# Third-order products of a factorization network: one block-diagonal matmul per step replaced by sixteen 32x32 squares of the array

**Trace summary.** The page is one execution under the profiler, slowest core; times in us unless marked ns, Lnnn a source line. Parts: engine busy times, 40 slices in busy tenths (PEclk is TensorE's granted clock), DMA queues, the critical chain, the costliest instruction groups (busy, mean ns, idle before and its releaser), DMA issues.

```text
span 497.7 us, 12855 instructions
## 1 busy us (share of the span) xinstructions
PE 467.3 (94%) x4720; PEld 445.7 (90%) x4720; DVE 374.9 (75%) x1323; ACT 199.3 (40%) x521; POOL 332.5 (67%) x328
## 2 busy tenths in 40 slices
PE   2994888889999999999999999999999999999997
PEld 1553887879999999999999999999999999999995
DVE  5989999689969797886959595968869595849000
ACT  7648523404334252424242433425242424243432
POOL 6878877777777777777777777777777777500000
PEclk9997989999999999999999999999999999999999
DMA  7511020012121202011121111120201112100000
GB/s 262 197 22 44 13 59 15 13 25 51 23 52 18 56 14 58 13 41 32 25 47 23 49 22 50 18 54 12 60 13 31 41 25 47 22 6 12 7 8 0
DMA packets 22043, 19.64 MB, mean 39 GB/s; under 512 B 7080, under 2 KB 18800, under 8 KB 22016
## 3 DMA queue, kind: packets, MB, share of 16 engines
q1 hardware_dynamic: 11776, 14.04, 8.9%
q0 software_dynamic: 10240, 5.26, 7.3%
HBM read 16.23 MB, written 0.01 MB: 33 GB/s over the span
## 4 chain that ended last, share of the span: by engine, by line
PE 87%; DVE 9%; DMA 1%; issue 1%; ACT 1%; SPq 0%; DVEq 0%; ACTq 0%
PE acc_first L783 22%; PE acc_z L809 18%; PE acc_second L792 15%; PE acc_look L708 6%; PE acc_mlp L869 6%; PE acc_z L818 4%; PE acc_mlp L860 4%; PE acc_mlp L861 3%; DVE late L463 3%; PE acc_mlp L875 2%; PE acc_mlp L734 1%; DMA weights<-in_L_rec_W 1%; DVE pairs L634 1%; DVE diag L631 1%; DVE pairs L650 1%; PE acc_z L837 1%
## 5 line engine op out<-in xcount | busy, mean ns | idle before, releaser
L401 POOL DMA_INDIRECT rows<-in_tbl,ids_all x320 | 331.6, 1036 | 99.3 <-issue 97.2
L783 PE MATMUL acc_first<-diag,pairs 128*127 128x108 f32 x1024 | 139.1, 279 | 9.6 <-DVE pairs L650 9.6
L783 PEld LDWEIGHTS acc_first<-diag,pairs 128*127 128x127 f32 x1024 | 124.7, 193 | 13.9 <-DVE pairs L650 8.0
L792 PE MATMUL acc_second<-diag,pairs 128*89 128x92 f32 x1024 | 102.6, 244 | 0.0
L809 PE MATMUL acc_z<-trip,weights 127*128 127x128 f32 x832 | 98.0, 276 | 1.2 <-ACT weights L975 0.8
L1016 ACT COPY trip<-acc_first 127x432 f32<-127x432 f32 x128 | 66.4, 519 | 80.7 <-PE acc_first L783 78.4
L809 PEld LDWEIGHTS acc_z<-trip,weights 127*128 127x128 f32 x832 | 95.3, 192 | 1.5 <-ACT weights L975 1.0
L792 PEld LDWEIGHTS acc_second<-diag,pairs 128*89 128x89 f32 x1024 | 93.7, 159 | 0.0
L631 DVE COPY diag<-raw 32x416 f32<-32x416 f32 x128 | 71.2, 557 | 26.8 <-PE acc_second L792 23.5
L634 DVE TENSOR_TENSOR pairs<-raw 128x288 f32<-128x288 f32 (+8 forms) x288 | 71.3, 321 | 0.0
L650 DVE TENSOR_TENSOR pairs<-raw 128x288 f32<-128x288 f32 x128 | 56.0, 449 | 0.0
(11 more groups left out here) (101 smaller groups left out, 421.4 us busy)
## 6 DMA issues: line engine op xcount, KB each, us to landing
ids_int<-in_ids_small SPq DMA_DIRECT2D x17, 384.0 KB, 3.6
rows<-in_tbl,ids_all POOLq DMA_INDIRECT x320
gram<-trip SPq DMA_DIRECT2D x112, 8.5 KB
trip<-trip SPq DMA_DIRECT2D x90, 18.0 KB
weights<-in_L_rec_W SPq DMA_DIRECT2D x2, 512.0 KB, 10.1
top<-in_W_top SPq DMA_DIRECT2D x2, 512.0 KB, 10.3
pairs<-in_rows_small SPq DMA_DIRECT2D x1, 800.0 KB, 8.3
trip<-trip SPq DMA_DIRECT2D x32, 8.5 KB
```

Of the source, the lines that this page charges most:

```text
L401: nc.gpsimd.indirect_dma_start(out=rows[t % 2][:, EMB * f:EMB * (f + 1)], out_offset=None, in_=tables[f], in_offset=bass.IndirectOffsetOnA ...
L783: ins = nc.tensor.matmul(acc_first[n % 2][0:FIRST, FIELDS1 * G * x:FIELDS1 * G * (x + 1)], pairs[half % 2][:, t, 0:FIRST], diag[half % 2][ ...
L792: ins = nc.tensor.matmul(acc_second[n % 2][0:SECOND, SECOND_FIELDS * G * x:SECOND_FIELDS * G * (x + 1)], pairs[half % 2][:, t, FIRST:COLS] ...
```

**Starting point.**

| what | before |
|---|---|
| median of 3 runs | 498.77 us (498.52 to 499.18) |
| the profiled execution | 499.86 us |
| its span on the core | 497.7 us |
| TensorE matmul busy | 467.3 us (94%), 4720 records |
| TensorE weight load busy | 445.7 us (90%) |
| VectorE busy | 374.9 us (75%) |
| GpSimd busy | 332.5 us (67%) |
| ScalarE busy | 199.3 us (40%) |
| chain that ended last | PE 87%, DVE 9% of the span |

**Task.**

```
# 2048 tokens, 26 embedding fields of 32 numbers each, two "compressed interaction" layers
e  = stack([tbl_f[ids[:, f]] for f in range(26)], axis=1)          # (2048, 26, 32)
x1 = einsum('bik,bjk,hij->bhk', e,  e, W1) + b1                    # h = 128
x2 = einsum('bik,bjk,hij->bhk', x1, e, W2) + b2                    # h = 128
z  = sum(concat([x1, x2], axis=1), axis=-1)                        # sum over k: (2048, 256)
h  = relu(concat([z, dense_ctx], axis=1) @ W_top1 + b_top1)        # 272 -> 512
h  = relu(h @ W_top2 + b_top2)                                     # 512 -> 256
y  = h @ W_top3                                                    # 256 -> 1
```

**Modification.** The block-diagonal matrix and its copies on VectorE go. A token's fields (26 and a column of ones, 27 columns) become weights of one 32x32 square of the array: the token's 32 partitions choose the square's rows, and the pair columns, now in four quarters of 52, stream through; quarter j writes to output partitions 32j and following, token g to PSUM bank g. That makes 16 matmuls of 32x27 weights and 52 columns for each step in place of two over the whole array. ScalarE empties the four banks after each quarter of a tile (8 steps), in 16 copies of 416 columns, as many copies as before. The sums of a tile become 34 + 6 + 3 matmuls, and they are made during the next tile, between its quarters; the MLP moves back by one tile more. Raw fields and triples are double-buffered.

```diff
-            def triple_banks(i, n):
-                half, s = divmod(n, BANKS_PER_HALF)
-                if s == 0:
-                    pe.wait_ge(half_ready, i * (HALVES * HALF_STEPS) + HALF_STEPS * (half + 1))
-                wait_for(pe, triples_copied, i * (2 * BANKS_PER_BLOCK) + 2 * (n - 1) - 1)
-                for x in range(BANK_STEPS):
-                    t = BANK_STEPS * s + x
-                    ins = nc.tensor.matmul(
-                        acc_first[n % 2][0:FIRST, FIELDS1 * G * x:FIELDS1 * G * (x + 1)],
-                        pairs[half % 2][:, t, 0:FIRST],
-                        diag[half % 2][:, t, :, :].rearrange("p j g -> p (j g)"), start=True, stop=True)
-                ins.then_inc(triples_done, 1)
...
+            def await_squares(i, n):
+                half, s = divmod(n, 2)
+                if s == 0:
                     pe.wait_ge(half_ready, i * (HALVES * HALF_STEPS) + HALF_STEPS * (half + 1))
+                wait_for(pe, triples_copied, i * (QUARTERS_PER_BLOCK * G) + G * n)
+
+            def squares(i, n):
+                half, s = divmod(n, 2)
+                for x in range(QUARTER):
+                    t = QUARTER * s + x
+                    for j in range(G):
+                        for g in range(G):
+                            lanes = slice(EMB * g, EMB * (g + 1))
+                            ins = nc.tensor.matmul(
+                                acc_triple[g][SQUARE * j:SQUARE * j + FIELDS1, SLOTS * x:SLOTS * (x + 1)],
+                                raw[n // QUARTERS % 2][lanes, QUARTER * (n % QUARTERS) + x, :],
+                                pairs[half % 2][lanes, t, SLOTS * j:SLOTS * (j + 1)], start=True, stop=True)
                 ins.then_inc(triples_done, 1)
+            def full_product():
+                nc.tensor.matmul(acc_triple[0][:, SLOTS * QUARTER:512], identity[:, :],
+                                 identity[:, 0:512 - SLOTS * QUARTER], start=True, stop=True)
...
-                for j in range(lo, hi):
-                    nc.tensor.matmul(acc_z[:, cols], weights1[0:FIRST, j, :], trip1[0:FIRST, j, cols],
-                                     start=(j == 0), stop=False)
+                for s in range(lo, hi):
+                    nc.tensor.matmul(acc_z[:, cols], weights[:, s, :], trip[q % 2][:, s, :],
+                                     start=(s == 0), stop=False)
...
+            def tile(i, q, look=True, more=True):
+                for n in range(QUARTERS):
+                    squares(i, QUARTERS * q + n)
+                    for r in RESULTS_AFTER[n]:
+                        mlp_result(i, q - 2, r)
                     if look and n in (LOOK8_AFTER, LOOK10_AFTER):
                         look_up(i, q, 2, int(n == LOOK10_AFTER))
+                    following = (i, QUARTERS * q + n + 1)
+                    if n < QUARTERS - 1:
+                        sum_triples(i, q - 1, SUMS_BY[n], SUMS_BY[n + 1] - 1)
+                        await_squares(*following)
+                        sum_triples(i, q - 1, SUMS_BY[n + 1] - 1, SUMS_BY[n + 1])
+                    else:
                         sum_cross(i, q - 1)
+                        sum_pairs(i, q - 1, following if more else None)
...
# VectorE, for each half tile
-                    for g in range(G):
-                        lanes = slice(EMB * g, EMB * (g + 1))
-                        nc.vector.tensor_copy(diag[half % 2][lanes, :, 0:FIELDS, g], x[lanes]).then_inc(half_ready, 1)
...
# ScalarE, for each quarter of a tile
+                for g in range(G):
+                    at = EMB * g + QUARTER * m
+                    nc.scalar.copy(trip[q % 2][:, :, at:at + QUARTER],
+                                   acc_triple[g][:, 0:SLOTS * QUARTER].rearrange("p (t s) -> p s t", s=SLOTS)
+                                   ).then_inc(triples_copied, 1)
```

More of the change, by code:

```diff
@@ L22 @@
 HALVES = 2 * TILES_PER_BLOCK
[L23 to L26, removed]
+QUARTERS = 4
+QUARTER = STEPS // QUARTERS
+QUARTERS_PER_BLOCK = TILES_PER_BLOCK * QUARTERS
 ROWS8, ROWS10 = 1000, 1250
@@ L48 @@
 assert NB_ == NC and NA == 8
[L51 to L59, removed]
 ONE = FIELDS
 FIELDS1 = FIELDS + 1
-SECOND_FROM = 4
-SECOND_FIELDS = FIELDS1 - SECOND_FROM
-KEPT = NC + 1
+ROW_OF = {A0: 10, B0: 18, C0: 0}
+ONE_ROW = 9
+TOP_ROWS = NC + 1
+WITHIN_Q = 34
+CROSS_A = NA // G
+CROSS_Q = CROSS_A * NB_
+SLOTS = WITHIN_Q + CROSS_Q
+COLS = G * SLOTS
+LONG_AT = {9: 0, 8: 9, 7: 17, 6: 24, 4: 30}
+SHORT_AT = {5: 0, 3: 5, 2: 8, 1: 10}
+A_AT = {8: (2, 11), 7: (2, 19), 5: (2, 26), 3: (2, 31), 6: (3, 21), 4: (3, 27), 2: (3, 31), 1: (3, 33)}
+RAW_Q, RAW_AT = 3, 11
+ONES_Q, ONES_AT = 3, 20
 ROW_B = NA * FIELDS
@@ L72 @@
 W = PAIRS + 1
[L76 to L91, removed]
+FOLD = 3
+CROSS_SUMS = CROSS_Q // FOLD
+MIXED = NA + NB_
+ONE_ROWS = 2 * SLOTS
+GRAM_FIELDS = (14, 1, 2)
+GRAM_ROWS = (GRAM_FIELDS[0] * NC, ONE_ROWS + GRAM_FIELDS[1] * NC, ONE_ROWS + GRAM_FIELDS[2] * NC)
+GRAMS = len(GRAM_FIELDS)
+assert sum(GRAM_FIELDS) == MIXED and max(GRAM_ROWS) <= P
+SUMS = WITHIN_Q + CROSS_SUMS
+WEIGHTS = SUMS + GRAMS
+SQUARE = P // G
+WIDE_WITHIN = SQUARE * G * WITHIN_Q
+WIDE_CROSS = SQUARE * G * CROSS_SUMS
 DENSE_PAIRS = [(a, b) for a in range(SPLITS) for b in range(SPLITS) if a + b < 2 * SPLITS - 2]
@@ L117, in build @@
         rows = [sb(f"rows{i}", [P, FIELDS * EMB]) for i in range(2)]
-        raw = sb("raw", [P, STEPS, FIELDS])
+        raw = [sb(f"raw{i}", [P, STEPS, FIELDS1]) for i in range(2)]
         sums_flat = sb("sums", [P, FIELDS1 * W])
@@ L172, in build @@
         zero_one = sb("zero_one", [P, 2])
[L175 to L185, removed]
+        wide = sb("wide", [P, WIDE_WITHIN + WIDE_CROSS + GRAMS * P])
+        z = wide[:, 0:2 * BLOCK].rearrange("p (m n) -> p m n", n=BLOCK)
+        hid1 = wide[:, 2 * BLOCK:6 * BLOCK].rearrange("p (m n) -> p m n", n=BLOCK)
+        hid2 = wide[:, 6 * BLOCK:8 * BLOCK].rearrange("p (m n) -> p m n", n=BLOCK)
+        wide_blocks = wide[:, 0:WIDE_WITHIN].rearrange("p (s j f) -> p s j f", j=G, f=SQUARE)
+        wide_within = wide_blocks.rearrange("p s j f -> p f j s")
+        wide_rest = wide[:, WIDE_WITHIN:WIDE_WITHIN + WIDE_CROSS + GRAMS * P]
+        wide_cross = wide_rest[:, 0:WIDE_CROSS].rearrange("p (u j r) -> p r j u", j=G, r=SQUARE)
+        wide_gram = wide_rest[:, WIDE_CROSS:WIDE_CROSS + GRAMS * P].rearrange("p (m r) -> p m r", r=P)
+        w1_rows = wide_rest[:, 0:FIELDS * FIELDS]
+        w2_t = weights[:, 0:FIELDS, :]
         dense_t = sb("dense_t", [P, TOKENS], BF16)
@@ L242, in build @@
         look_added = sem("look_added")
-        gram_ready = sem("gram_ready")
-        folded = sem("folded")
+        gram_ready = [sem(f"gram_ready{i}") for i in range(2)]
+        folded = [sem(f"folded{i}") for i in range(2)]
         z_done = sem("z_done")
@@ L252, in build @@
         dense_jobs = [range(t, t + 4) for t in range(0, TILES, 4)]
-        wide1_jobs = [range(j, min(j + 4, FIELDS1)) for j in range(0, FIELDS1, 4)]
-        wide2_jobs = [range(j, min(j + 4, SLOTS)) for j in range(0, SLOTS, 4)]
+        wide1_jobs = [range(j, min(j + 4, WITHIN_Q)) for j in range(0, WITHIN_Q, 4)]
+        wide2_jobs = [range(j, min(j + 4, WEIGHTS)) for j in range(WITHIN_Q, WEIGHTS, 4)]
         SUMS_FROM = 0
@@ L259, in build @@
         JOBS = WIDE2_FROM + len(wide2_jobs)
[L265 to L274, removed]
+        RESULTS_AFTER = ((0, 1), (2, 3), (4, 5), (6,))
+        SUMS_BY = (0, 12, 23, WITHIN_Q)
+        LOOK8_AFTER, LOOK10_AFTER = 1, 2
+        IDS_AFTER = 1
+        WIDE_CLEARS = 4
         ONEHOTS = PER8 + PER10
@@ L281, in build, with place, within_at, gram_at @@
         OWN_COPIES = 2 * (NA + NB_ + NC)
-        PIECES = 4
+        PIECES = G
         TENS_BY = (4, 6, 8, 9, 10)
         assert NA // 2 + PIECES == PER8 and TENS_BY[-1] == PER10
-        HALF_STEPS = G + 1 + NB_ + NA + PIECES
-        def pair_column(l0, d):
-            return OFF_A[d] if l0 == A0 else OFF_BC[d] + (NC - d) * (l0 == C0)
+        HALF_STEPS = 1 + NB_ + NA + PIECES
+        def place(l0, d):
+            if l0 == A0:
+                return A_AT[NA - d]
+            n = NB_ - d
+            if n in LONG_AT:
+                return int(l0 == B0), LONG_AT[n]
+            return 2 + int(l0 == B0), SHORT_AT[n]
+        def within_at(l0, d, c0, num, n):
+            j, s = place(l0, d)
+            row = ROW_OF[c0]
+            return wide_within[:, row:row + num, j, s:s + n]
+        def gram_at(j, s, n):
+            at = SLOTS * (j % 2) + s
+            return wide_gram[:, 1 + j // 2:2 + j // 2, at:at + n]
         def pair_run(c0, num, row, wid, n, d):
@@ L363, in _ @@
                 cols = columns(t)
[L365 to L376, removed]
+                sp.wait_ge(triples_copied, QUARTERS * G * (t + 1))
+                parts = trip[t % 2]
+                for j in range(G):
+                    for n in range(1, FOLD):
+                        at = SQUARE * j + TOP_ROWS * n
```

(168 more changed lines are left out.)

187 lines of the change are left out of this document (79 added, 108 removed).

**Outcome.** The kernel now needs 58.4% more time.

The changed kernel takes 790.73 us (median of four runs) against 498.81 us: 1.584 times as long, interval 1.581 to 1.587. The forecast was 475 us, with a range of 430 to 540. The median holds one run of 809.38 us that the ratio leaves out as disturbed.

The account below looks back on a forecast made before the run. TensorE was taken to bound the loop: 12.2 - 8.2 - 1.8 - 0.5 = 1.7 us a tile saved, 27 us over sixteen, less perhaps 3 for longer preparation and end, giving 475 us, range 430 to 540.

Parts of the forecast that it names:

- TensorE sets the time: In the loop, TensorE is busy for all of a 100 us stretch, so only its own time per tile counts.
- The block-diagonal products removed are worth 12.2 us a tile: On TensorE, eight groups of four steps, 1.53 us each, go: about 12.2 us a tile saved.
- The 8.2 us a tile for the squares: On TensorE, 512 small products, 1024 records, are added a tile, with several squares at work at once: 8.2 us.
- The sums grow by 1.8 us a tile: A tile's sums on TensorE grow from 35 to 43 matmuls at 0.23 us: plus 1.8 us.
- The 0.5 us a tile for four switches: On TensorE, switches between squares and the whole array add 0.5 us a tile.
- strongest rival: Only the four row groups overlap: a tile's squares cost 11.5 us, the kernel about 525 us; no chance of its own.
- the granted clock stay at 1.00: TensorE's granted clock, 1.00 in the 100 us loop stretch before, gets no term for a change in the sum.
- The worse rival: The squares' weight loads go one after another, 24 ns each, 24 us a tile, some 720 us; chance one in ten.

**Why the prediction was wrong.**

The main cause is the number of TensorE instructions. A tile's triples took 64 fp32 products over the whole array before, 256 instructions (a weight load and a matmul, each twice for fp32); in squares they take 512 products, 2,048 instructions. The kernel took 790.7 us in place of 498.8. With the same instructions and half the columns in each square it took 821.3 us; with the same products in half the instructions (operands cut to bf16) it took 553.1 us, and the squares went from 368 to 147 us.

The instructions cost in two ways. First, TensorE waits for its own code. The profile's instruction queue moved 162 packets of 16 KB against 14 before, about one for every 256 TensorE instructions. The two-tile loop body of some 1,250 instructions was fetched once and stayed (no packet starts between 155.4 and 437.7 us); that of some 4,900 is fetched again in each turn. TensorE stood idle for 144.6 us at the squares, and 85 gaps between its starts, 164 us, end 1.0 to 1.75 us after such a packet landed; in the kernel before none does. With the squares in a short loop, so that the body stayed loaded, the kernel took 707.0 us, and 812.3 us with the same products written out: ending the fetches is worth 105 us, net of what the short loop costs. The packets alone would outlast the kernel before: at 3.5 to 4.1 us from one to the next, 162 of them take some 570 to 660 us (an estimate from those distances; single packets start closer, 3.0 us apart at the least in this kernel, and no run shows what pace a long row of them can keep).

Second, the short loops that ended the fetches, or most of them, were slow in another way. With one step of squares in a turn of the loop, or two, a record cost 14 to 15 ns at full clock, and 17 ns over all, so the squares still took about 280 us, against 203 us for the triples before, and the kernel 707.0 and 703.3 us. Straight code between its stops was faster: 9.4 ns a record at full clock (8.3 with half the columns, 8.0 as bf16), which would make 154 us of all the squares. Each record takes two instructions in all three, and halving the columns takes off 12%, so the number of instructions looks like the limit there too; that is argued and not shown. What slows the short loops stays open. No run keeps the squares loaded as straight code, so whether the change would pay without fetches is not shown.

The steps of the forecast, one by one:

- "TensorE sets the time" held, but by its instruction stream: its busy share fell from 94% to 77%.
- "The block-diagonal products removed are worth 12.2 us a tile" held: 203 us over sixteen tiles is 12.7.
- The 8.2 us a tile for the squares, 8 ns for each of 1,024 records, is the term of the sum that failed; no run shows it. What the runs showed in its place is a TensorE that waits for its instructions: 22.5 ns a record (368 us / 16,384 records), 23.0 us a tile. In bursts without a stop it was 9 to 10 ns (187 records in 1.90 us), so the pace itself was missed by a little and the supply of instructions by the rest. Against the 45 ns scaled from the whole-array records, this kernel had 2 times the speed over all and about 4.5 in its bursts.
- "The sums grow by 1.8 us a tile" was right as a count: 128 more matmuls, 256 records at 112 ns, 29 us. The sums' whole share rose by 89 us, because waits and the lower clock fell on them too.
- The 0.5 us a tile for four switches, in the sum and in the strongest rival, is a term that no run shows; it was somewhat low. At full clock 134 ns passed from the last record of a quarter to the next matmul and 205 ns from a whole-array matmul to the next squares, against 10 and 112 ns without a switch, which makes 0.9 us a tile.
- The sum let the granted clock stay at 1.00, a term put at nothing. It was 0.842 over the span. The records of whole-array fp32 matmuls cost 213 ns at the lower level and 112 at the higher; those at the lower level add about 50 us outside the squares (an estimate: 111 us more at the lower level than before, times (213 - 112) / 213). Stops are not all of that: with the fetches gone and TensorE busy for 91% of a stretch the clock was still 0.86. What in the squares brings it down was not tried apart.
- The strongest rival, only the four row groups overlapping at 11.5 us a tile and 525 us, had the direction right, but not the size (23.0 us a tile) nor the reason: in bursts the squares overlapped better than that, and the stops for code made up the loss.
- The worse rival, weight loads one after another at 24 ns a record and 720 us, came near in its figure and was wrong in its mechanism: halving the weight columns, and the streamed ones, changed the squares from 368 to 351 us.

Of the 292 us, then, about 165 lie at the triples (145 us of idle time there; the other 223 us, short gaps and the lower clock among them, are no less than the 203 us before), 29 in more sums, and about 50 in the lower clock; the other 50 or so are stops at the loop's jumps, waits in the sums and lookups, not told further apart.

**What to carry to other kernels.**

Count the instructions before cutting a matmul into small ones: sixteen squares that share the array still need sixteen weight loads and sixteen matmuls, twice that in fp32 (16,384 records of each for 8,192 products here, 8,192 as bf16). Compare the loop's body with what stays loaded: when the instruction queue's packets go from a few to one per 256 instructions (14 to 162 here), an engine that is idle with nothing to wait for may be waiting for code: look whether its stops end behind the packets. If a forecast hangs on a pace that no row shows, its range must reach down to the next limit in the row of instructions.

**What the runs showed of the hardware.**

- A TensorE loop of about 1,350 instructions ran with no fetch inside it (16 packets in all, none of them started between 214 and 621 us); with about 1,870 it was fetched again in each turn (68). Where between the two the fetches begin is not shown.
- A 16 KB instruction packet of the changed kernel is about 1 us on its way (median 1.02, 0.88 to 1.48), but where two stops in a row end behind packets, half of the 34 pairs start 3.5 to 4.1 us apart: 256 instructions in that time are 14 to 16 ns each, or 27 to 32 ns a record of two instructions, where the squares run at 10 ns in a burst without a stop (187 records in 1.90 us).
- Every kernel with the small squares had a lower granted clock: 0.842, 0.872 with no fetch in the loop, 0.771 with half the columns, 0.829 to 0.895 in the other four, against 0.990 for the block-diagonal products. Why is not shown.
